# Seven block products for the up projections of a mixture-of-experts ViT block

**Profile.** How to read it: one execution, slowest core, us unless ns; L and a number is a source line. 1 busy time by engine, 2 the same in 40 slices (tenths; PEclk the granted TensorE clock), 3 DMA queues, 4 the chain that set the end, 5 groups by cost and what they waited for, 6 DMA issues and landing times.

```text
span 4147.5 us, 71274 instructions
## 1 busy us (share of the span) xinstructions
PE 4064.5 (98%) x26688; PEld 2915.5 (70%) x26688; DVE 2495.5 (60%) x3711; ACT 2101.7 (51%) x2953; POOL 1906.8 (46%) x2269
## 2 busy tenths in 40 slices
PE   7899999999999999999999999999999999999998
PEld 4577777777777777777777777777777777777776
DVE  5565666656666656566566665565665666655652
ACT  5554455544555444555445554445554455544451
POOL 3344544434545445444444453454444444434555
PEclk8999999999999999999999999999999999999999
DMA  3122222222222222222222222222222222222222
GB/s 113 48 71 70 68 75 72 71 75 63 73 75 74 72 72 68 73 72 71 77 63 73 72 75 74 72 66 73 75 68 75 65 72 72 73 75 61 66 80 65
DMA packets 602817, 297.50 MB, mean 72 GB/s; under 512 B 132465, under 2 KB 593649, under 8 KB 601969
## 3 DMA queue, kind: packets, MB, share of 16 engines
q1 hardware_dynamic: 599456, 292.86, 24.9%
q10 hardware_dynamic: 3024, 0.09, 0.0%
HBM read 279.93 MB, written 12.91 MB: 71 GB/s over the span
## 4 chain that ended last, share of the span: by engine, by line
PE 86%; DVE 7%; issue 3%; ACT 2%; POOL 1%; DMA 0%; DVEq 0%; POOLq 0%; ACTq 0%; SPq 0%
PE ps L1010 30%; PE ps L1041 25%; PE ps L1102 5%; PE ps L1068 5%; PE ps L1053 5%; PE ps L1084 5%; PE ps L1143 4%; DVE lows L765 3%; PE ps L1152 3%; PE ps L1160 2%; DVE xn L749 1%; ACT probs L485 1%; DVE probs L692 1%; PE ps L994 1%; PE ps L1109 1%
## 5 line engine op out<-in xcount | busy, mean ns | idle before, releaser
L1010 PE MATMUL ps<-xn,w1s 128*128 128x394 f32 x4096 | 1578.1, 507 | 2.0 <-DVE den L702 1.8
L627 ACT ACTIVATE hT<-ps,b1s 128x394 f32<-128x394 f32 x1024 | 603.4, 589 | 1213.0 <-PE ps L1010 1208.5
L403 POOL TENSOR_TENSOR hT<-hT 128x394 f32<-128x394 f32 x512 | 562.7, 1099 | 1368.8 <-ACT hT L627 837.0
L1010 PEld LDWEIGHTS ps<-xn,w1s 128*128 128x128 f32 x4096 | 732.4, 190 | 492.2 <-issue 118.5
L692 DVE SCALAR_TENSOR_TENSOR probs<-probs,ps 99x788 f32<-99x788 f32 x512 | 483.4, 970 | 561.0 <-ACT probs L485 560.9
L1041 PEld LDWEIGHTS ps<-hT,w_s 128*128 128x128 f32 x4096 | 704.3, 189 | 151.5 <-POOL hT L405 7.4
L1041 PE MATMUL ps<-hT,w_s 128*128 128x197 f32 x4096 | 766.1, 329 | 5.2 <-POOL hT L405 5.1
L765 DVE TENSOR_REDUCE lows<-ps 99x8 f32<-99x1576 f32 (+1 forms) x256 | 460.2, 1799 | 366.1 <-PE ps L1068 364.3
L1041 PEld LDWEIGHTS ps<-hT,w_a 128*128 128x128 f32 x3072 | 529.3, 189 | 109.3 <-issue 0.6
L1041 PE MATMUL ps<-hT,w_a 128*128 128x197 f32 x3072 | 574.8, 330 | 0.0
L490 ACT ACTIVATE probs<-probs 99x1576 f32<-99x1576 f32 x256 | 388.6, 1518 | 185.8 <-DVE probs L692 185.8
(11 more groups left out here) (97 smaller groups left out, 3905.5 us busy)
## 6 DMA issues: line engine op xcount, KB each, us to landing
w1s<-in_w SPq DMA_DIRECT2D x1024, 128.0 KB, 2.3
w_a<-in_w SPq DMA_DIRECT2D x384, 256.0 KB, 3.0
x<-in_xT SPq DMA_DIRECT2D x30, 1188.0 KB, 5.6
out_rows<-rows SPq DMA_DIRECT2D x256, 48.0 KB
hT<-in_w SPq DMA_DIRECT2D x4, 1024.0 KB, 13.9
out_rows<-rows SPq DMA_DIRECT2D x128, 2.5 KB
x<-in_xT SPq DMA_DIRECT2D x6, 198.0 KB, 4.5
w_s<-in_xT SPq DMA_DIRECT2D x1, 1188.0 KB, 8.1
```

Of the source, the lines that this page charges most:

```text
L403: nc.gpsimd.tensor_tensor(t13(c), b[:, :, 1, :], b[:, 0], ALU.subtract).then_inc(t_ready, 1)
L627: nc.scalar.activation(hidden(c)[:, half], two(ps[:, U0 + up_turn(j) % 2, 0:N]), ACT.Relu, bias=b1s[:, e, g + half * COUPLES:g + half * CO ...
L1010: ins = mm(ps[:, U0 + up_turn(j) % 2, 0:N], w1s[:, g, kk, half * P:(half + 1) * P], xn2[:, n % 2, kk, :], start=kk == 0, stop=kk == DK - 1)
```

**Old kernel.**

- median of three runs: 4149.86 us
- the profiled execution: 4150.3 us, its span 4147.5 us
- busy share of the span: PE 98%, PEld 70%, DVE 60%, ACT 51%, POOL 46%
- granted TensorE clock, mean: 0.993 of full speed
- chain that ended last: PE 86%, DVE 7%, issue 3%, ACT 2%, POOL 1%
- of that, ups (L1010) and downs (L1041): 30% and 25%
- DMA: 297.50 MB, 72 GB/s

**Task.**

```python
h = concat(cls_tok, patches @ W.T + b + pos)            # (64, 197, 256)
h = h + attention(layernorm(h))                         # 16 heads, rational function in place of exp
x = layernorm(h)
u = sigmoid(x @ Wu + bu)                                # one gate per token
k = clip(ceil(u * 4), 1, 4)
hid = relu(einsum('bsd,edf->bsef', x, W1) + b1)         # "ups": 256 -> 1024, for each of 4 experts
y = einsum('bsef,efd->bsed', hid, W2) + b2              # "downs": 1024 -> 256
out = sum over i of where(k >= i, u / i, 0) * y[expert (s + i - 1) % 4]
h = h + out
```

**Modification.** Per couple the up projection is a product of a 2x2 arrangement of weight blocks (two input halves, two blocks of hidden features) with a 2x2 arrangement of token blocks (two input halves, two images). It is now done with seven products of 197 columns in place of four of 394 columns. The three middle results that several outputs share are formed as a running sum: a product is added to the same place in PSUM, and the place is read in between (`up_p1`, `up_v`, `up_x` on ScalarE); VectorE adds these to the remaining products (`up_sums_1`, `up_sums_2`). The ReLU of one half is done by ScalarE, of the other by GpSimd, both in SBUF. The weight sums are formed once by GpSimd at the start, written to DRAM, and streamed from there with the plain blocks, seven blocks per couple into two buffers. The downs keep their seven products, with running sums of the same kind, read by ScalarE (`down_p1`, `down_v`, `down_x`), and two VectorE sums in place of six operations; their products are spread differently over the list (`PLACES`). Some ScalarE, VectorE and TensorE pieces of the attention change their place in the order (`invert`, `halves`, `normal`, `weigh`, `project_v`). The diff, cut:

```diff
+        w1_sums = nc.dram_tensor("w1_sums", (E, FB // 2, P, 4, P), F32, kind="Internal").ap()
-        w1s = sb("w1s", [P, 4, DK, 2 * P])
+        w1s = sb("w1s", [P, 2, 7, P])
+        PLACES = {2: ((0, 0, 4),), 3: ((1, 0, 4),), 4: ((2, 0, 4),), 5: ((3, 0, 4),), 6: ((4, 0, 4),), 7: ((5, 0, 3),),
+                  8: ((5, 3, 4), (6, 0, 1)), 9: ((6, 1, 4),)}
 # SyncE
+            def load_x_part(c):
+                e, g = c // COUPLES % E, c % COUPLES
+                wait(sp, up_first_done, 2 * c - 2)
+                sp.dma_start(w1s[:, c % 2, 0], w1[e][:, 0, g * P:(g + 1) * P]).then_inc(wx_in[c % 2], 16)
+                sp.dma_start(w1s[:, c % 2, 1], w1_sums[e, g, :, 0]).then_inc(wx_in[c % 2], 16)
+            def load_z_part(c):
...
+                sp.dma_start(w1s[:, c % 2, 4:7], w1_sums[e, g, :, 1:4]).then_inc(wz_in[c % 2], 16)
 # GpSimd
+            def token_sums(b):
...
+            def relu_2(c):
+                pool.wait_ge(u2_ready, c + 1)
+                nc.gpsimd.tensor_scalar(hidden2(c), hidden2(c), 0.0, None, ALU.max).then_inc(r2_ready, 1)
             def hidden_sums(c):
...
+                nc.gpsimd.tensor_tensor(hidden_t(c, 0), b12, b11, ALU.subtract).then_inc(t_ready, 1)
+                pool.wait_ge(r2_ready, c + 1)
+                nc.gpsimd.tensor_tensor(hidden_t(c, 1), b12, b22, ALU.subtract).then_inc(t_ready, 1)
...
+                nc.gpsimd.tensor_tensor(b12, b22, hidden_t(c, 0), ALU.subtract).then_inc(t_ready, 1)
...
+                nc.gpsimd.tensor_tensor(hidden_t(c, 2), b21, b12, ALU.subtract).then_inc(t_ready, 1)
 # ScalarE
+            def up_p1(c):
+                act.wait_ge(up_first_done, 2 * c + 1)
...
+                nc.scalar.activation(hidden(c)[:, 0:S], up_first(c), ACT.Identity, bias=bias1(c, 0)).then_inc(up1_kept, 1)
+            def up_v(c):
+                act.wait_ge(up_first_done, 2 * c + 2)
...
+                nc.scalar.activation(hidden(c)[:, S:N], up_first(c), ACT.Identity, bias=bias1(c, 0)).then_inc(upv_kept, 1)
+            def up_x(c):
+                act.wait_ge(up_first_done, 2 * c + 3)
+                wait(act, u2_ready, c)
+                nc.scalar.activation(up_xs[:], up_first(c), ACT.Identity, bias=bias1(c, 1)).then_inc(upx_kept, 1)
+            def relu_1(c):
+                act.wait_ge(u1_ready, c + 1)
+                nc.scalar.activation(hidden(c), hidden(c), ACT.Relu).then_inc(r1_ready, 1)
+                def evens(s):
+                    c = n * STEP + s
+                    if c >= 2 and (has_n or has_t and s < 2):
+                        relu_1(c - 2)
+                    if c >= 1 and (has_n or has_t and s == 0):
+                        up_x(c - 1)
+                    if has_n:
+                        up_p1(c)
+                def odds(s):
+                    if has_n:
+                        up_v(n * STEP + s)
 # VectorE
+            def up_sums_2(c):
...
+                nc.vector.tensor_tensor(two(hidden2(c)), two(up_second), up_xs[:].unsqueeze(1).broadcast_to((P, 2, S)), ALU.add).then_inc(u2_ready, 1)
+            def up_sums_1(c):
...
+                nc.vector.tensor_tensor(hidden(c), up_second, hidden(c), ALU.add).then_inc(u1_ready, 1)
 # TensorE
+            def up_half_1(c, ends, begins):
+                old, w = c - 1, w1s[:, (c - 1) % 2]
+                wait(pe, upv_kept, c)
+                if ends:
+                    pe.wait_ge(wz_in[old % 2], 32 * (old // 2 + 1))
+                    ins = add_product(up_first(old), w[:, 5], xt13[:, old // STEP % 2, 1])
+                if begins:
...
+                    ins = add_product(up_first(c), w1s[:, c % 2, 0], tokens(c, 0, 0), start=True)
+                ins.then_inc(up_first_done, 1)
+                if ends:
+                    wait(pe, u1_ready, old)
+                    pe.wait_ge(xt_ready, at(old // STEP, 4, 4))
+                    add_product(up_second[:, S:N], w[:, 4], xt13[:, old // STEP % 2, 0], start=True)
+                    add_product(up_second[:, 0:S], w[:, 3], xt4[:]).then_inc(up_second_done, 1)
+            def up_half_2(c, ends, begins):
+                old, w = c - 1, w1s[:, (c - 1) % 2]
+                if begins:
+                    pe.wait_ge(xt_ready, at(c // STEP, 4, 3))
+                    wait(pe, upx_kept, c)
+                    pe.wait_ge(up1_kept, c + 1)
+                    add_product(up_first(c), w1s[:, c % 2, 1], tokens(c, 0, 1)).then_inc(up_first_done, 1)
+                if ends:
+                    pe.wait_ge(u2_ready, c)
+                    add_product(up_second[:, S:N], w[:, 6], tokens(old, 1, 1))
+                    add_product(up_second[:, 0:S], w[:, 2], tokens(old, 1, 0), start=True).then_inc(up_second_done, 1)
```

More of the change, by code:

```diff
@@ L47, in vit_block @@
     LAST = PAIRS - 1
-    RING, RING4 = 6, 7
+    RING, RING2, RINGT = 6, 8, 5
     with ExitStack() as ctx:
@@ L70, in vit_block @@
         b2s = sb("b2s", [P, E, DK])
[L71 to L75, removed]
+        small = sb("small", [P, 5, DK])
+        bias_e, pos_c, cls_c, bo_c, wu_c = (small[:, i, :] for i in range(5))
         ones = sb("ones", [P, P])
@@ L134, in vit_block @@
         ws_ready = sem("ws_ready")
-        w1_in = [sem(f"w1_in{c}") for c in range(4)]
+        raw1_in = [sem(f"raw1_in{e}") for e in range(E)]
+        us_ready = sem("us_ready")
+        us_out = sem("us_out")
+        wx_in = [sem(f"wx_in{i}") for i in range(2)]
+        wz_in = [sem(f"wz_in{i}") for i in range(2)]
         x_in = sem("x_in")
@@ L198, in vit_block @@
         gate = sem("gate")
-        up_done = sem("up_done")
-        relu_ready = sem("relu_ready")
+        xt_ready = sem("xt_ready")
+        up_first_done = sem("up_first_done")
+        up_second_done = sem("up_second_done")
+        up1_kept = sem("up1_kept")
+        upv_kept = sem("upv_kept")
+        upx_kept = sem("upx_kept")
+        u1_ready = sem("u1_ready")
+        u2_ready = sem("u2_ready")
+        r1_ready = sem("r1_ready")
+        r2_ready = sem("r2_ready")
         t_ready = sem("t_ready")
         prod_done = sem("prod_done")
[L204 to L207, removed]
+        down1_kept = sem("down1_kept")
+        downv_kept = sem("downv_kept")
+        downx_kept = sem("downx_kept")
+        d1_ready = sem("d1_ready")
+        d2_ready = sem("d2_ready")
         yw_ready = sem("yw_ready")
@@ L239, in weight_of @@
             return padded(w_e[:, e * 2 * GP:(e + 1) * 2 * GP])
[L242 to L248, removed]
         def weighed(b, a):
-            return ps[:, Y1 if b == 0 else U0 + weigh_turn(a) % 2, :]
+            return ps[:, Y1, :]
         def block_of(pair, k):
@@ L313, in store @@
                     sp.dma_start(to[full:N, a], rows[32 * a:32 * a + N - full, :, full:NROW]).then_inc(rows_out, 16)
[L315 to L320, removed]
+            def load_x_part(c):
[4 more added lines that the diff above has]
+            def load_z_part(c):
+                e, g = c // COUPLES % E, c % COUPLES
+                wait(sp, up_second_done, 2 * c - 2)
+                sp.dma_start(w1s[:, c % 2, 2:4], w1[e][:, 1, :].rearrange("p (h g x) -> p h g x", h=2, g=COUPLES)[:, :, g]).then_inc(wz_in[c % 2], 16)
+                sp.dma_start(w1s[:, c % 2, 4:7], w1_sums[e, g, :, 1:4]).then_inc(wz_in[c % 2], 16)
             def load_a(x, i):
-                wait(sp, prod_done, at(x - 1, PRODUCTS, (1, 3, 7)[i]))
+                wait(sp, prod_done, at(x - 1, PRODUCTS, (1, 7, 5)[i]))
                 f, m = ((0, 0), (1, 0), (1, 1))[i]
@@ L334, in _ @@
             for e in range(E):
+                sp.dma_start(hT[:, e * FB * D:(e + 1) * FB * D], w1[e].rearrange("p k f -> p (k f)")).then_inc(raw1_in[e], 16)
+            for e in range(E):
+                sp.wait_ge(us_ready, 4 * e + 4)
+                for i, k, half in ((0, 0, 0), (1, 1, 1), (2, 0, 1), (3, 1, 0)):
+                    sp.dma_start(w1_sums[e, :, :, i].rearrange("g p c -> p g c"), raw1(e)[:, k, half]).then_inc(us_out, 16)
+                sp.wait_ge(us_out, 64 * e + 64)
                 sp.dma_start(hT[:, e * FB * D:(e + 1) * FB * D], w2[e].rearrange("p k d -> p (k d)")).then_inc(w2_in[e], 16)
-            for c in range(4):
-                load_w1(0, c)
+            load_x_part(0)
             for i in range(3):
@@ L347, in step @@
                         store(t)
[L348 to L353, removed]
+                    c, x = n * STEP + s, n * E + s // 4
+                    if has_n and c + 1 < PAIRS * STEP:
+                        load_x_part(c + 1)
+                    if has_n:
+                        load_z_part(c)
+                    if has_n and s % 4 == 2 and x > 0:
+                        load_a(x, 0)
+                    if s % 4 in (0, 1) and x > 1 and (has_n or has_t and s < 2):
+                        load_a(x - 1, (2, 1)[s % 4])
             run_steps(step)
@@ new lines, in token_sums @@
+            def token_sums(b):
+                n2 = xn2[:, b % 2]
+                b12 = n2[:, 0, S:N]
```

(163 more changed lines are left out.)

221 lines of the change are left out of this document (109 added, 112 removed).

**Forecast.** The prediction took TensorE to bound the kernel, busy 126.31 of a pair's 127 us. Its sum was 4150 - 235 (ups) + 45 (new waits) + 10 (start) = 3970 us, with a range of 3915 to 4075 us.

**Effect.** Run time went down by 1.7%.

The changed kernel takes 4079.81 us (median of four runs, 4075.9 to 4081.26), the kernel before 4149.48 us; the ratio is 0.9831, with a 95% interval of 0.9814 to 0.9848. It is 70 us faster, where 180 us were forecast. The profiled execution took 4075.9 us, its span 4074.1 us.

What follows compares the result with a forecast made beforehand.

Steps and rivals of the forecast that it cites:

- the price of the ups: Up projections: cost falls from 49.24 to the downs' 41.89 us a pair, 7.35 us less, 235 us over 32 pairs.
- doubled number of weight loads: Ups' TensorE records: the added weight loads cost nothing extra, being already in the 41.89 us price the downs pay.
- as long as nothing else ends last: Whole kernel: a shorter TensorE list shortens the time only on this condition; 235 us was expected from the ups.
- 78 us to spare in a pair: VectorE, in one pair's 127 us: claimed 78 us of its own to spare, staying near 75% after the change.
- 1.5 us of new waits a pair, from ScalarE's reads: Attention part: ScalarE almost wholly filled, TensorE waits for its running-sum reads; about 1.5 us a pair, some 45 us in all.
- The weight sums lengthen the start by about 10 us: Kernel start: forming the weight sums and their trip to DRAM add about 10 us.
- The strongest way to be slower: Couples: two of three ScalarE reads lie open between TensorE's products, adding 429 us, about 4344 us; slower overall given 0.09.

**Why the prediction was right in direction and wrong in size.**

**Main cause.** TensorE bounds the kernel and its list did get shorter, so the kernel is faster: with the kernel before changed in nothing but the ups' records (fourteen of 197 columns per couple in place of eight of 394; one quarter product of a couple left out), the time fell from 4150 to 4031 us. Of these 119 us the rest of the change, its added work and its new order, takes back 49 us, which leaves 70 us. The forecast had 235 us from the ups, 45 us of new waits and 10 us of a longer start, so 180 us; the runs give 162 us from the ups, of which 43 us do not arrive even without added work, and the 49 us.

**The step that failed first: the price of the ups.** The forecast took the busy time of the groups of records, 49.24 us a pair for the wide ups and 41.89 us for the narrow downs, and so 235 us. Busy time also counts up to 0.17 us a group in which the next group already runs, and these overlaps are more for the ups (4.8 us a pair) than for the downs (3.1 us). From start to start, a wide record costs 0.331 us and a narrow one 0.1665 us: 5.07 us a pair, 162 us in all; with narrow ups alone the distances in the trace add up to 5.1 us a pair less. This term was mis-sized by 73 us. (The forecast's "doubled number of weight loads" is 224 in place of 128 a pair, 1.75 times as many.)

**The condition "as long as nothing else ends last" did not hold.** With narrow ups alone the period fell by 3.74 us, not 5.07 us: TensorE's waits for VectorE's row minima grew from 18.7 to 41.1 us, and those for its polynomial step ahead of a mean from 7.1 to 16.8 us. That is 32 of the 40 us that 30 periods fell short. The forecast gave VectorE 78 us to spare in a pair; that is what it was busy, and 49 of 127 us were free. Even so it was busy 61% by the average, but these pieces stand in a serial chain. A shorter list on one engine can uncover such chains, without any new work.

**"1.5 us of new waits a pair, from ScalarE's reads": the size near, the place wrong.** Against the run with narrow ups alone the period is 0.94 us longer, against the records' price 2.3 us. But ScalarE's reads end few of the waits, under 4 us in the whole span. The new recurring waits are an up for its streamed weight sums (17.7 us), and the first q projection for VectorE (29.1 us). With the pixel load cut to a sixth, the first of them is gone (0.6 us) and the time is 27 us lower, at 4053 us: beside that load the weight sums land in 5.0 us in place of 2.6 us. This price was not in the forecast at all. With VectorE's reciprocal cut alone the time is 8 us lower, with ScalarE's ReLU cut alone 11 us, with both 27 us; even then 19.8 us of the second wait are left. So ScalarE does press in the attention part, as forecast, but together with VectorE's queue: by the chain of waits the row norms come late from ScalarE, and VectorE's polynomial step stands behind them.

That the size came out near is in part luck. The waits for the row minima and ahead of the mean, 41.1 and 16.8 us with narrow ups alone, are 10.7 and 0.8 us in the changed kernel, so new waits and old ones nearly cancel: TensorE is idle 131 us in place of 119 us. The other 33 us of the difference lie in the busy time of its equally many records, and their cause stays open.

**"The weight sums lengthen the start by about 10 us": not seen.** The first up starts at 130.0 us in the changed kernel and 126.7 us before, but at 125.7 to 131.6 us in kernels with the same start as the changed one.

**What the forecast left out: the end.** In the last two pairs, with little or no attention beside the experts, the longer list of GpSimd shows: 204.1 us against 196.3 us before, and 189.5 us with narrow ups alone. With GpSimd's ReLU cut to one column in these two pairs they took 196.7 us, in one execution; the other half of the loss stays open.

**The strongest way to be slower** (two of three ScalarE reads open in each couple, 4344 us) did not occur: waits that these reads end come to under 4 us, as TensorE's other work lies between a product and the read of its running sum.

**What to carry to other kernels.**

Price matmuls from start to start (in the chain, or from the starts in the timeline), not by the difference of two groups' busy times. When an engine that is 98% busy gets a shorter list, ask which serial chain of another engine stands right behind it: here such chains took a quarter of the gain with no new work at all. A new stream of weights has to be set beside the largest load already there, in the stretch where both run, not beside the mean DMA share. And when two versions differ by some us, set all their waits side by side: here the two new waits alone nearly add up to the loss, but old ones had gone at the same time.

**What the runs showed of the hardware that was not expected.**

In these groups a narrow record is hardly dearer per column than a wide one: 0.1665 us for 197 columns (0.845 ns each), 0.331 us for 394 (0.840 ns each), though each record has a weight load of 0.189 us by its own record. The loads overlap one another: in the changed kernel four in a row, at 2018.46 us, take 0.69 us together. The weight loads' busy share rose from 70% to 82% while the time fell.

The start of the program varies from one profiled execution to the next, and the granted TensorE clock with it. Among five profiled kernels with the very same start, these two begin their ups last (131.6 us, VectorE's reciprocal cut) and first (125.7 us, ScalarE's ReLU cut). After the window and its length come the busy times, PE first; the last three columns are clock, DMA share and GB/s:

```profile
0.00:125.00 125.00, 87.76 (x672) 59.14 (x672) 74.42 (x100) 58.97 (x83) 59.55 (x55) 0.82 0.49 157
```

```profile
0.00:125.00 125.00, 85.16 (x690) 55.37 (x691) 75.51 (x103) 58.48 (x83) 58.50 (x55) 0.86 0.49 157
```

In this part TensorE waits for a third of the time, and the clock moves between its two levels (1.2 and 2.4 GHz). In the kernel before and in the changed one it then stays at the higher level up to the last pair (mean 1.00 from 140 us to 4030 and 3950 us). A few us between two profiled executions can thus come from the start alone.
